# Numerical features packed into 48 rows twice, and their eight products put in one run

**Profiler page.** One profiled execution on the slowest core, in us unless ns is written; L12 is line 12 of the kernel. 1 busy time (PEld: TensorE's weight loads), 2 busy tenths in 40 slices (PEclk: granted clock), 3 DMA queues, 4 the chain that ended last, 5 costly groups with the idle time before them and its releaser, 6 DMA issues.

```text
span 642.8 us, 8760 instructions
## 1 busy us (share of the span) xinstructions
PE 597.5 (93%) x3184; PEld 530.2 (82%) x3184; DVE 254.6 (40%) x506; ACT 259.6 (40%) x394; POOL 412.4 (64%) x423
## 2 busy tenths in 40 slices
PE   0096999999999999899999999999999999999998
PEld 0096998999999999799998888888888888888885
DVE  5445668633425432253063331362254333050223
ACT  4123456534646432163253331462344332261323
POOL 6777777777777777777777777777777775000000
PEclk9999999999999999999999999999999999999999
DMA  7739499989999677767775577777675576555500
GB/s 231 271 93 376 144 368 382 330 283 346 332 318 316 206 256 235 245 201 243 232 242 192 149 230 224 228 222 221 222 221 157 160 220 218 196 196 197 196 34 0
DMA packets 82968, 146.77 MB, mean 228 GB/s; under 512 B 14523, under 2 KB 15301, under 8 KB 82926
## 3 DMA queue, kind: packets, MB, share of 16 engines
q1 hardware_dynamic: 69604, 132.55, 60.4%
q0 software_dynamic: 13312, 13.66, 9.9%
q10 hardware_dynamic: 10, 0.01, 0.0%
HBM read 133.05 MB, written 13.12 MB: 227 GB/s over the span
## 4 chain that ended last, share of the span: by engine, by line
PE 58%; POOL 30%; issue 9%; DMA 2%; DVE 0%; ACT 0%; SPq 0%; DVEq 0%
POOL rows L263 30%; PE bank L578 17%; PE bank L579 17%; PE bank L580 17%; DMA rows<-emb,idx 2%; PE bank L589 1%; PE bank L588 1%; PE bank L594 1%; PE bank L608 1%; DMA par<-params 0%; PE bank L592 0%; PE bank L633 0%; DVE turned L444 0%; PE bank L691 0%; ACT prob L376 0%
## 5 line engine op out<-in xcount | busy, mean ns | idle before, releaser
L263 POOL DMA_INDIRECT rows<-emb,idx x416 | 410.7, 987 | 129.1 <-issue 125.9
L277 ACT CAST w_h<-w_in 128x1024 fp32r<-128x1024 f32 x125 | 128.8, 1048 | 188.3 <-DMA w_in<-w 71.9
L578 PE MATMUL bank<-x_h,w_h 128*128 128x512 f32 (+3 forms) x520 | 182.4, 351 | 9.4 <-DVE x_l L447 9.4
L579 PE MATMUL bank<-x_l,w_h 128*128 128x512 f32 (+3 forms) x520 | 181.9, 350 | 0.0
L580 PE MATMUL bank<-x_h,w_l 128*128 128x512 f32 (+3 forms) x520 | 181.8, 350 | 0.0
L578 PEld LDWEIGHTS bank<-x_h,w_h 128*128 128x128 f32 x520 | 99.6, 192 | 20.2 <-DVE x_l L447 10.4
L578 PE MATMUL bank<-even_h,w_h 128*128 128x512 f32 (+3 forms) x310 | 108.0, 349 | 0.3
L579 PE MATMUL bank<-even_l,w_h 128*128 128x512 f32 (+3 forms) x310 | 107.7, 347 | 0.0
L580 PE MATMUL bank<-even_h,w_l 128*128 128x512 f32 (+3 forms) x310 | 107.7, 347 | 0.0
L580 PEld LDWEIGHTS bank<-x_h,w_l 128*128 128x128 f32 x520 | 99.4, 191 | 9.8
L579 PEld LDWEIGHTS bank<-x_l,w_h 128*128 128x128 f32 x520 | 99.5, 191 | 9.7
(11 more groups left out here) (78 smaller groups left out, 466.6 us busy)
## 6 DMA issues: line engine op xcount, KB each, us to landing
w_l<-lo_kept SPq DMA_DIRECT2D x200, 256.0 KB, 3.4
w_in<-w0e SPq DMA_DIRECT2D x130, 256.0 KB, 4.6
w_in<-w SPq DMA_DIRECT2D x120, 256.0 KB, 4.3
lo_kept<-w_l SPq DMA_DIRECT2D x25, 512.0 KB, 6.6
rows<-emb,idx POOLq DMA_INDIRECT x416, 3.6
h_f<-w SPq DMA_DIRECT2D x1, 512.0 KB, 6.5
h_f<-w0n SPq DMA_DIRECT2D x1, 308.0 KB
cat_in<-cat SPq DMA_DIRECT2D x1, 208.0 KB, 2.6
```

The source lines that it names most:

```text
L263: pool.indirect_dma_start(rows[q][:, c, :], None, emb, bass.IndirectOffsetOnAxis(ap=idx[:, at:at + 1], axis=0)).then_inc(rows_here[q], 16)
L277: nc.scalar.copy(w_h[:, s, :], w_in[:, s, :]).then_inc(w_hi, 1)
L578: nc.tensor.matmul(dst, wh[:, cols], xh, start=False, stop=False)
L579: nc.tensor.matmul(dst, wh[:, cols], xl, start=False, stop=False)
```

**Old kernel.**

- median of 3 runs: 644.07 us (643.12 to 647.06)
- the profiled execution: 644.57 us, its span 642.8 us
- TensorE matmuls busy: 597.5 us (93%), 3184 matmuls
- TensorE weight loads busy: 530.2 us (82%)
- VectorE busy: 254.6 us (40%)
- ScalarE busy: 259.6 us (40%)
- GpSimd busy: 412.4 us (64%)
- products of the numerical features (line 608): 40

**Computes.**

```python
emb = emb_tables[table_ids, cat_features]
emb_flat = jnp.transpose(emb, (1, 0, 2)).reshape(emb.shape[1], NUM_TABLES * EMB_DIM)
x = jnp.concatenate([numerical_features, emb_flat], axis=1)
linear_out = jax.nn.relu(x @ w_wide + b_wide)
h = x
for w, b in ((w0, b0), (w1, b1), (w2, b2), (w3, b3)):   # widths 1024, 1024, 512, 256
    h = jax.nn.relu(h @ w + b)
dnn_out = h @ w4 + b4
return jax.nn.sigmoid(dnn_out + linear_out)
```

**Change tried.** The host lays the 13 features in 48 rows instead of 77: at rows 0, 13 and 32, and once more at 64, 77 and 96. Both x and w come in that form. Instead of a copy to fp32r on ScalarE with a subtraction on 13 rows, VectorE multiplies the tile by a column of ones and zeros (ones at rows 13 to 25 for x, 32 to 44 for w) into an fp32r tile and subtracts that from the tile. So rows 0 to 12 hold the value, the marked rows its rounding remainder. GpSimd no longer clears num_w and num_x. The weights w0n are loaded after the first four weight tiles and prepared after the first x tiles. The eight products of a unit come in one run behind input tiles 0 and 1, and take rows 0 to 47 for even banks and rows 64 to 111 for odd ones, in turn; input tile 0 now opens the sums.

```diff
@@ -38,7 +38,11 @@
 COL_AT = COL_B4 + 1
-COLS = COL_AT + 2 * Q
+COL_MX, COL_MW = COL_AT + 2 * Q, COL_AT + 2 * Q + 1
+COLS = COL_MW + 1
+HALF = P // 2
+ROWS = 48
+NROWS = HALF + ROWS
 
@@ -103,9 +107,10 @@
         x_l = sb("x_l", [P, XS, 2, UNIT], F32R)
-        num_in = sb("num_in", [BLK + NUM, UNIT])
-        num_x = sb("num_x", [P, UNIT], F32R)
-        num_w = sb("num_w", [P, D0], F32R)
+        num_in = sb("num_in", [NROWS, UNIT])
+        num_x = sb("num_x", [NROWS, UNIT], F32R)
+        num_m = sb("num_m", [NROWS, UNIT], F32R)
+        num_w = sb("num_w", [NROWS, D0], F32R)
         wide = sb("wide", [P, UNIT])
@@ -138,6 +143,7 @@
         num_hi, num_split = sem("num_hi"), sem("num_split")
+        wn_hi, wn_split = sem("wn_hi"), sem("wn_split")
         wide_added, wide_hi, wide_split = sem("wide_added"), sem("wide_hi"), sem("wide_split")
@@ -182,14 +188,14 @@
 
-        wn_in = h_f[0:2 * BLK + NUM, 0:2, :].rearrange("p s n -> p (s n)")
+        wn_m = even_h[0:NROWS, 0:2, :].rearrange("p s n -> p (s n)")
+        wn_in = h_f[0:NROWS, 0:2, :].rearrange("p s n -> p (s n)")
         w3_in = h_f[:, 2:4, :].rearrange("p s n -> p (s n)").rearrange("p (k n) -> p k n", k=M2)
...
             sp.dma_start(par[:], params).then_inc(params_here, 16)
-            sp.dma_start(wn_in, w0n).then_inc(wn_here, 16)
             sp.dma_start(num_in[:, 0:UNITS[0]], num_t[:, 0:UNITS[0]]).then_inc(num_here, 16)
@@ -239,6 +245,8 @@
                         load_lo(u, kt)
+                    if u == 0 and kt == WS - 1:
+                        sp.dma_start(wn_in, w0n).then_inc(wn_here, 16)
                     if n_next and kt == ST1:
@@ -248,8 +256,6 @@
             pool.memset(raw(ones[:]), 1.0).then_inc(const_set, 1)
-            pool.memset(raw(num_w[:]), 0.0)
-            pool.memset(raw(num_x[:]), 0.0).then_inc(const_set, 1)
 
@@ -296,10 +302,6 @@
 
-            def split_num(u, n):
-                act.wait_ge(num_here, 16 * (u + 1))
-                nc.scalar.copy(num_x[0:BLK + NUM, 0:n], num_in[:, 0:n]).then_inc(num_hi, 1)
-
             def evacuate(u, n, layer):
@@ -326,7 +328,6 @@
                 split_x(u, n, 0)
-                split_num(u, n)
 
@@ -379,9 +380,6 @@
             nc.scalar.copy(w3_h[:], w3_in).then_inc(fixed_hi, 1)
-            act.wait_ge(wn_here, 16)
-            act.wait_ge(const_set, 2)
-            nc.scalar.copy(num_w[0:2 * BLK + NUM, :], wn_in).then_inc(fixed_hi, 1)
             act.wait_ge(params_here, 16)
@@ -458,12 +456,13 @@
             def split_num(u, n):
-                dve.wait_ge(num_hi, u + 1)
+                dve.wait_ge(num_here, 16 * (u + 1))
+                nc.vector.tensor_scalar(num_m[:, 0:n], num_in[:, 0:n], par[0:NROWS, COL_MX:COL_MX + 1], None, ALU.mult).then_inc(num_hi, 1)
                 dve.wait_ge(wide_added, ADDS * u + 2)
...
                                                ALU.mult, ALU.add).then_inc(wide_added, 1)
-                nc.vector.tensor_tensor(num_x[2 * BLK:2 * BLK + NUM, 0:n], num_in[0:NUM, 0:n], raw(num_x[0:NUM, 0:n]),
-                                        ALU.subtract).then_inc(num_split, 1)
+                dve.wait_ge(num_hi, u + 1)
+                nc.vector.tensor_tensor(num_x[:, 0:n], num_in[:, 0:n], raw(num_m[:, 0:n]), ALU.subtract).then_inc(num_split, 1)
 
@@ -550,15 +549,17 @@
             last.then_inc(fixed_lo, 1)
-            dve.wait_ge(fixed_hi, 2)
-            for piece in range(PIECES):
-                of = slice(piece * PIECE, (piece + 1) * PIECE)
-                last = nc.vector.tensor_tensor(num_w[BLK:BLK + NUM, of], wn_in[0:NUM, of], raw(num_w[0:NUM, of]), ALU.subtract)
-            last.then_inc(fixed_lo, 1)
             for kt in range(WS):
...
             split_x(0, UNITS[0], 1)
+            dve.wait_ge(wn_here, 16)
+            nc.vector.tensor_scalar(wn_m, wn_in, par[0:NROWS, COL_MW:COL_MW + 1], None, ALU.mult).then_inc(wn_hi, 1)
+            dve.wait_ge(wn_hi, 1)
+            for piece in range(PIECES):
+                of = slice(piece * PIECE, (piece + 1) * PIECE)
+                last = nc.vector.tensor_tensor(num_w[:, of], wn_in[:, of], raw(wn_m[:, of]), ALU.subtract)
+            last.then_inc(wn_split, 1)
             each_unit(unit)
@@ -572,10 +573,10 @@
 
-            def products(dst, wh, wl, m, xh, xl, stop):
+            def products(dst, wh, wl, m, xh, xl, stop, start=False):
 
                 cols = m if isinstance(m, slice) else slice(m * P, (m + 1) * P)
-                nc.tensor.matmul(dst, wh[:, cols], xh, start=False, stop=False)
+                nc.tensor.matmul(dst, wh[:, cols], xh, start=start, stop=False)
                 nc.tensor.matmul(dst, wh[:, cols], xl, start=False, stop=False)
@@ -598,25 +599,28 @@
                 for m in tiles:
-                    last = products(bank[m][:, 0:n], w_h[:, s, :], w_l[:, s, :], m, x_h[:, xs, b, 0:n], x_l[:, xs, b, 0:n], stop)
+                    last = products(bank[m][:, 0:n], w_h[:, s, :], w_l[:, s, :], m, x_h[:, xs, b, 0:n], x_l[:, xs, b, 0:n], stop,
+                                    start=kt == 0)
                     if stop:
...
 
-            def numerical(u, n, m):
-
-                nc.tensor.matmul(bank[m][:, 0:n], num_w[:, m * P:(m + 1) * P], num_x[:, 0:n], start=True, stop=False)
+            def numerical(u, n):
+
+                pe.wait_ge(num_split, u + 1)
+                if u == 0:
+                    pe.wait_ge(wn_split, 1)
+                for m in (0, 1, 3, 2, 4, 5, 7, 6):
+                    rows_of = slice(m % 2 * HALF, m % 2 * HALF + ROWS)
+                    nc.tensor.matmul(bank[m][:, 0:n], num_w[rows_of, m * P:(m + 1) * P], num_x[rows_of, 0:n], start=False, stop=False)
 
...
 
-                pe.wait_ge(num_split, u + 1)
                 if u > 0:
...
                         wait_relu(pe, u - 1, t)
-                for m in early:
-                    numerical(u, n, m)
                 pe.wait_ge(x_split, KT0 * u + 1)
@@ -635,17 +639,14 @@
 
-                for m in fifth:
-                    numerical(u, n, m)
                 input_tile(u, n, 0, fifth)
...
                 wait(pe, logits_read, u)
-                for m in late:
-                    numerical(u, n, m)
                 input_tile(u, n, 0, late).then_inc(w_used, 1)
                 input_tile(u, n, 1, late).then_inc(w_used, 1)
+                numerical(u, n)
                 for kt in range(2, KT0):
@@ -710,8 +711,8 @@
 
-            pe.wait_ge(fixed_lo, 2)
-            pe.wait_ge(const_set, 2)
+            pe.wait_ge(fixed_lo, 1)
+            pe.wait_ge(const_set, 1)
 
@@ -731,11 +732,18 @@
 
-    def stacked(a, times):
-
-        out = np.zeros((BLK * (times - 1) + NUM, a.shape[1]), a.dtype)
-        for g in range(times):
-            out[BLK * g:BLK * g + NUM] = a
+    def stacked(a):
+
+        out = np.zeros((NROWS, a.shape[1]), a.dtype)
+        for at in (0, NUM, BLK, HALF, HALF + NUM, HALF + BLK):
+            out[at:at + NUM] = a
+        return out
+
+    def ones_at(at):
+
+        out = np.zeros((P, 1), np.float32)
+        for r in (at, HALF + at):
+            out[r:r + NUM] = 1
         return out
@@ -749,15 +757,15 @@
         np.broadcast_to(np.asarray(L0_rec_b_wide), (P, 1)), np.broadcast_to(np.asarray(L0_rec_b4), (P, 1)),
-        first_row.astype(np.float32), (first_row + VOCAB - 1).astype(np.float32)], axis=1)
+        first_row.astype(np.float32), (first_row + VOCAB - 1).astype(np.float32), ones_at(NUM), ones_at(BLK)], axis=1)
     cat = np.asarray(r_cat_features)
...
     arrays = {
-        "num_t": stacked(np.asarray(r_numerical_features).T, 2), "cat": np.concatenate([cat_full, cat_last], axis=1),
+        "num_t": stacked(np.asarray(r_numerical_features).T), "cat": np.concatenate([cat_full, cat_last], axis=1),
         "emb": np.asarray(L0_rec_emb_tables).reshape(TABLES * VOCAB, EMB),
-        "w0e": tiles(w0), "w0n": stacked(w0[:NUM], 3), "w1": np.asarray(L0_rec_w1), "w2": np.asarray(L0_rec_w2),
+        "w0e": tiles(w0), "w0n": stacked(w0[:NUM]), "w1": np.asarray(L0_rec_w1), "w2": np.asarray(L0_rec_w2),
         "w3": np.asarray(L0_rec_w3), "params": params,
```

**After the run.** The kernel needs nearly the same time, 0.38% more.

With the change the kernel takes 646.76 us (median of 12 runs, 644.04 to 648.85) against 644.11 us before (12 runs): a ratio of 1.0038, 95% interval 1.0023 to 1.0054. It is slower by about 2.6 us. The profiled execution took 648.85 us with a span of 647.1 us, so it is the slowest of the twelve, 2.1 us above their median; the one before (644.57, span 642.8) lies near its own.

What follows compares the result with a forecast made beforehand. The prediction took GpSimd's gathers to bound the kernel up to about 264 us and TensorE from there to the end. From 644.07 us, -1.8 + 0.4 + 0.2 = -1.2 us gave 642.8 us, range 641.0 to 645.3.

Steps and rivals of the forecast that it cites:

- the bounds: Whole kernel: GpSimd gathers set the pace up to 264 us, TensorE from 269.73 us; only units 3 and 4's sixteen products count.
- the term of 0.2 us for VectorE's effect on the gathers: GpSimd gathers: the extra VectorE multiplications may stretch them a little, put at +0.2 us.
- the sum: Whole kernel: -1.8 + 0.4 + 0.2 = -1.2 us, from 644.07 us.
- The gain of the products: Units 3 and 4 on TensorE: neighbouring products in different halves overlap, saving half of 3.6 us, 1.8 us.
- its correction: Both ends of each product run: filling and draining where full-height products follow half-height ones, +0.4 us.
- The rival: Halves don't overlap, four height changes drain some 0.3 us each, gathers slow by 0.5 us: 645.8 us; no separate chance.

**Why the prediction was wrong.**

The prediction said 642.8 us; 646.76 were measured, 2.65 us more than before where 1.2 us less were forecast. Figures from inside an execution are of the two profiled ones, 4.3 us apart; the one with the change is the slowest of its twelve.

**What it said of the bounds held.** It said that the gathers of GpSimd set the pace up to about 264 us, that TensorE sets it from there, and that shorter products in units 0, 1 and 2 therefore bring nothing. The two profiles agree: of the 4.3 us, 2.90 arose up to the last long wait of TensorE for a gather (in unit 2) and 2.27 in the rest of unit 2, and the gain of the products shows in units 3 and 4 alone, -0.87 us.

**The step that failed is the term of 0.2 us for VectorE's effect on the gathers.** It was put down as a little stretching by an extra multiplication. In the profiles gather 200 of 416 starts at 265.58 instead of 262.75 us, and the wait that hangs on it ends 2.90 us later. In two other profiles with the same VectorE instructions gather 200 started at 265.87 us (with twelve products of zeros added) and 264.38 us (with all eight numerical products in one half), so the delay is 1.6 to 3.1 us where 0.2 were allowed. This is the main cause of the slower kernel, and it is not the amount of VectorE's work. The change closed the short pauses between VectorE instructions at the start of a unit. Before, the subtraction for the low parts of x wrote to partition 64 while its neighbours wrote to partition 0, and it stood alone: 0.03 us of pause ahead of it and 0.04 us behind. After, everything there starts at partition 0, and the addition on 13 rows, the subtraction and eight to twelve weight subtractions follow with no pause. A gather that starts in this run is held until 0.82 us after the run ends: 3.53 us instead of 1.23 us at the change to unit 1 (gather 74), with 12 rather than 8 subtractions in the unbroken run even 4.64 us. As every gather follows the one ahead, this moves later ones. Two runs show it. With pauses on both sides of that subtraction, and otherwise the whole change, the kernel took 643.21 us, 0.9996 of the kernel before (0.9973 to 1.0019), and gather 200 started at 262.51 us. With the kernel before, in which only the subtraction and the addition were swapped so that the addition runs into the weight subtractions, it took 646.18 us, 1.0038 of before (1.0017 to 1.0059), the ratio of the whole change. The whole change also has the gain of the paired products, so the swap accounts for most of its loss and not surely for all.

The Trainium skill, VectorE: DVE Perf Modes, "Two Vector instructions with no wait between them", says that an instruction starts only when every earlier one has finished if one of its inputs starts in another quadrant of 32 partitions than the first input of the last instruction that read that memory, or its output in another than the last output into it. By that rule the subtraction that wrote to partition 64, and the one behind it, had to pause, and the ones after the change need not; the trace agrees: before, the subtraction ended at 100.49 us and the next began at 100.53; after, it ended at 100.13 and the next began at 100.06. The Trainium skill, SBUF — State Buffer, "Who interferes with whom", says that a VectorE instruction with two SBUF inputs contends with a GpSimd instruction that reads SBUF, that the ports they share are an exclusive lock, and that whoever issues first has them for the whole instruction. The trace agrees that gathers are held, but here over a run of many instructions and not of one. The same section of the Trainium skill tells that tensor_tensor was not seen to stall transfers that GpSimd issues. The trace agrees for one gather before the change, which started at 101.11 us amid eight such subtractions and took 0.99 us; but where such subtractions followed the addition on 13 rows without a pause, a gather was held until they ended.

**The fall of TensorE's clock was not in the sum.** With its last long wait, for the low parts of x in unit 2, ending 2.90 us later TensorE idled 5.43 instead of 2.86 us, and ran at 1.2 GHz from 272.63 to 277.65 us, which made the rest of unit 2 2.27 us longer. This is from the two profiles. That this loss appears in every execution is not shown: in other profiles of kernels with the change the clock stayed up after 2.93 us of idling (a wait moved) and fell after 2.82 us (two pauses). Twelve products of zeros put ahead of the wait gave 1.0024 of before (0.9998 to 1.0051), too close to 1.0038 to settle it by time. The mean granted clock of every execution points to a frequent loss: it was 0.992 or lower in 10 of 12 executions with the change, in 2 of 10 with the products of zeros added, and in 15 of 46 of the kernel before that were timed beside the variants. Such a mean does not say where in the execution the clock was low; every profile also has a low stretch between 51 and 68 us, where the gathers set the pace.

**The gain of the products was right in kind, and its correction mis-sized.** The prediction put two halves working at once at -1.8 us in units 3 and 4, less 0.4 us for the changes of tile height. The overlap is there: eight products take 1.13 us in two halves and 2.04 us with all of them in one half, 0.9 us per unit. The changes of height cost 0.42 us per run of eight, 0.84 us in the two units, twice the 0.4. Net 1.0 us instead of 1.4 (0.87 by the lengths of units 3 and 4 in the two profiles). The Trainium skill, TensorEngine Tiling (Array Packing), "Key Properties", says that tiles of the array operate independently and that a change of the tiling mode drains the engine; by that rule the intervals at both ends of the run should be longer, and the trace agrees: 0.32 and 0.33 us between starts instead of 0.23.

**The rival came nearest for half a reason.** It gave 645.8 us, from halves that do not overlap and gathers slowed by 0.5 us. The halves do overlap; the gathers were delayed by 1.6 to 3.1 us, several times as much.

What stays open: why a run that contains the addition on 13 rows holds a gather and weight subtractions alone do not. The number of rows, the order, and where the gather stands in its own course when the run begins were not told apart. And the 1.0 us that the paired products leave once the pauses are back is read from the trace; the times (0.9996, 0.9973 to 1.0019) neither show nor exclude it.

**What to carry to other kernels.**

Where gathers on GpSimd set the pace, look not only at how much work VectorE has but at whether its instructions end before the next begin. A harmless change of rows can close pauses that let the gathers through, and waits on the instructions just issued put them back. Here two such waits did; the first of them alone (647.47 us) did not, and the second alone was not tried. Packing half-height products pays only for a run long enough to cover its two changes of height (here 0.42 us, against 0.9 us from eight products), and only where TensorE is what sets the end.

**What the runs showed that was not expected.**

- A held gather ends 0.82 us after the last VectorE instruction of the unbroken run, in runs of up to 14 instructions: 100.91 against 100.09, 102.45 against 101.63, 105.97 against 105.15. It was so in the kernel before as well: gather 74 ended at 100.81 us, the single addition on 13 rows at 99.98.
- Adding waits to VectorE made the kernel faster. Without them the change took 646.76 us where the kernel before took 644.11; with two of them it took 643.21 us where the kernel before took 643.60.
- TensorE's lower clock came after idle times of 2.82, 3.39 and 5.43 us, and did not come after 2.86 and 2.93 us. After 3.57 us (all products in one half) it came six products late. In that range the length of the idle time alone does not say whether it will.
- Behind the last long wait the same products of 448 columns keep slightly different paces from one execution to another. Before, five of them start 0.207 us apart on the mean (270.62 to 271.65 us in the chain of waits); with the two instructions swapped, ten start 0.202 us apart (273.84 to 275.86 us). The same 378 products up to unit 3 took 77.86 us (from 271.65) and 76.40 us (from 273.64). Over unit 2 this made up for the lower clock: both take 79.8 us from the wait to the first product of unit 3.
